# Graph attention on one chip: the last three tiles shared anew, slots added in pairs, longer fills

**Trace summary.** The page is one execution under the profiler, slowest core; times in us unless marked ns, Lnnn a source line. Parts: engine busy times, 40 slices in busy tenths (PEclk is TensorE's granted clock), DMA queues, the critical chain, the costliest instruction groups (busy, mean ns, idle before and its releaser), DMA issues.

```text
span 667.7 us, 5718 instructions; the slowest of 8 cores (637.0 to 667.7 us)
## 1 busy us (share of the span) xinstructions
PE 341.7 (51%) x1324; PEld 265.3 (40%) x1324; DVE 435.2 (65%) x1553; ACT 107.6 (16%) x307; POOL 459.4 (69%) x601
## 2 busy tenths in 40 slices
PE   5988998200000046328523944583277239235995
PEld 4766885100000035216312823372165128123874
DVE  5577989443234899199836897698859762521741
ACT  2433441120000020002002000200200020310760
POOL 3533516888785047887888888888888888888610
PEclk9988999755555559558756975695678568656998
DMA  8699749973332613334733843483333333333310
GB/s 252 201 307 356 262 158 309 282 201 95 79 97 73 252 33 83 94 84 137 295 90 85 310 126 85 106 339 89 87 101 87 92 83 98 90 89 104 87 39 12
DMA packets 27794, 97.61 MB, mean 146 GB/s; under 512 B 7041, under 2 KB 10754, under 8 KB 26978
## 3 DMA queue, kind: packets, MB, share of 16 engines
q0 software_dynamic: 15888, 44.76, 25.2%
q1 hardware_dynamic: 11282, 52.31, 22.0%
q10 hardware_dynamic: 576, 0.00, 0.0%
HBM read 87.22 MB, written 9.83 MB: 145 GB/s over the span
## 4 chain that ended last, share of the span: by engine, by line
POOL 42%; DVE 18%; issue 16%; PE 15%; DMA 6%; another core or an unknown queue 1%; ACT 1%; DVEq 1%; SPq 0%; ACTq 0%; POOLq 0%
POOL gath L443 31%; POOL gath L462 10%; PE p_h L746 9%; DVE top_v L899 6%; PE p_h L712 4%; DVE top_j L905 4%; DMA gath<-in_x_dram 4%; DMA h_rows<-gath 2%; DVE stats L852 1%; PE p_tr L700 1%; DVE key_hi L960 1%; DVE key_lo L960 1%; DVE list_lo L955 1%; DVE list_hi L955 1%
## 5 line engine op out<-in xcount | busy, mean ns | idle before, releaser
L443 POOL DMA_INDIRECT gath<-h_rows,idx x331 | 323.9, 978 | 88.6 <-issue 69.1
L746 PE MATMUL p_h<-gath,ident 128*128 128x264 f32 x820 | 236.8, 456 | 203.3 <-POOL gath L462 161.4
L746 PEld LDWEIGHTS p_h<-gath,ident 128*128 128x128 f32 x820 | 181.9, 226 | 254.7 <-POOL gath L462 172.8
L905 DVE FIND_INDEX8 top_j<-top_v,adj_t 128x8 uint32<-128x256 f32 x256 | 102.0, 420 | 15.9 <-issue 15.9
L462 POOL TENSOR_TENSOR gath<-gath 128x256 f32<-128x256 f32 x120 | 76.9, 640 | 35.0 <-ACT gath L610 32.9
L899 DVE MAX8 top_v<-adj_t 128x8 f32<-128x256 f32 x256 | 86.2, 410 | 16.7 <-issue 13.6
L1056 DVE TENSOR_TENSOR gath<-gath,p_tr 128x1024 f32<-128x1024 f32 (+4 forms) x32 | 78.0, 2480 | 5.2 <-ACT p_tr L609 4.7
L712 PE MATMUL p_h<-gath 128*128 128x264 f32 (+1 forms) x256 | 67.0, 408 | 6.9 <-ACT gath L558 6.9
L434 POOL TENSOR_SCALAR gath<-gath,rstd,nmr 128x256 f32<-128x256 f32 x64 | 35.5, 566 | 50.4 <-PE p_tr L700 36.7
L609 ACT ACTIVATE p_tr<-z 128x512 f32<-128x512 f32 x7 | 4.2, 602 | 407.8 <-DVE z L1045 407.8
L712 PEld LDWEIGHTS p_h<-gath 128*128 128x128 f32 x256 | 48.7, 200 | 15.6 <-ACT gath L558 8.1
(11 more groups left out here) (138 smaller groups left out, 278.6 us busy)
## 6 DMA issues: line engine op xcount, KB each, us to landing
adj_t<-in_adj_dram SPq DMA_DIRECT2D x6, 4096.0 KB
h_rows<-gath SPq DMA_DIRECT2D x16, 528.0 KB, 4.4
adj_t<-in_adj_dram SPq DMA_DIRECT2D x16, 512.0 KB, 16.1
gath<-in_x_dram SPq DMA_DIRECT2D x3, 2048.0 KB, 15.2
gath<-h_rows,idx POOLq DMA_INDIRECT x331
gath<-in_x_dram SPq DMA_DIRECT2D x2, 512.0 KB, 7.3
gath<-in_x_dram SPq DMA_DIRECT2D x1, 1024.0 KB, 13.1
out_dram<-o_buf SPq DMA_DIRECT2D x8, 128.0 KB
```

The source lines that it names most:

```text
L443: pool.indirect_dma_start(slots[:, row(t, s), :], None, h_rows[:, :], bass.IndirectOffsetOnAxis(ap=idx[:, t % 2, s:s + 1], axis=0)).then_i ...
L746: last = mm(p_a[t % 2], ident[:, :], rows[:, s, :], start=(first and s == 0), stop=(stop and s == n - 1))
L905: last = V.max_index(top_j[:, TOP * n:TOP * n + TOP], top_v[:, TOP * n:TOP * n + TOP], adj_t[:, t % 2, n * SEG:(n + 1) * SEG])
```

**Timings so far.**

| | before |
|---|---|
| time, median of 3 | 672.07 us (667.34 to 674.56) |
| the profiled execution | 669.24 us |
| span of its slowest core (core 3) | 667.7 us |
| spans of the other cores | 637.0 to 649.6 us |
| GpSimd busy | 459.4 us (69%) |
| DVE busy | 435.2 us (65%) |
| TensorE busy | 341.7 us (51%) |
| ACT busy | 107.6 us (16%) |
| GpSimd's share of the chain that ended last | 42% |
| TensorE's share of that chain | 15% |

**Task.**

```python
def gnn(x, adj, W, We, be, a_src, a_dst, Wr, br):      # H = 8 heads, D = 32
    h = (x @ W.T).reshape(n, H, D)
    s_src = jnp.einsum('nhd,hd->nh', h, a_src)
    s_dst = jnp.einsum('nhd,hd->nh', h, a_dst)
    attn = s_src[:, None, :] + s_dst[None, :, :] + adj[:, :, None] * We[:, 0] + be
    attn = jnp.where((adj > 0)[:, :, None], attn, -jnp.inf)
    attn = softmax(leaky_relu(attn, 0.2), axis=1)
    return jnp.einsum('ijh,jhd->ihd', attn, h).reshape(n, H * D) + x @ Wr.T + br

h = jnp.maximum(layernorm(x), 0.0)
out = x + gnn(h, adj, W, We, be, a_src, a_dst, Wr, br)
```

**Modification.** Tile 5 (`T - 3`) now has 12 slots weighed by GpSimd instead of 20, and ACT weighs 8. In tile 6, GpSimd weighs 4 slots instead of ACT. In tile 6 DVE also adds its weighed slots 4 to 15 and 16 to 35 in pairs (`fold`), so TensorE adds 6 and 10 there instead of 12 and 20. Between the later gathers of tile 7, fills stand where GpSimd weighed. The fills, those of tiles 0 and 1 too, are 320 elements wide instead of 224. The counts on `sum_ok` are written as a function.

```diff
--- before.py
+++ after.py
@@ -34,15 +34,12 @@
 LEAD = 4
 BUSY = 14
 HOISTED = 2
-SHARE = 20
-SHARE_LATE = 4
-OWN = STRIDE - SHARE
+OWN = 20
 POOLED = 20
+POOLED_LATE = (12, 4, 0)
 LENT = 8
 ENDS = 3
-OTHERS = STRIDE - POOLED
-ACT_SUM = 4 if OTHERS > OWN else 3
-NG = ACT_SUM + POOLED // 4
+NG = 8
 FIRST = 36
 SHARE_FIRST = 8
 STEP = 4
@@ -170,7 +167,7 @@
         begin = sb("begin", [P, T + 1])
         end = sb("end", [P, T])
         lap_i = sb("lap_i", [P, LAP], I32)
-        idle = sb("idle", [P, 224])
+        idle = sb("idle", [P, 320])
         lap_n = sb("lap_n", [P, LAP])
         lap_key = sb("lap_key", [P, LAP], U32)
         crowded = sb("crowded", [P, T])
@@ -227,15 +224,34 @@
 
         def own(t):
 
-            return STRIDE - (SHARE_LATE if t == T - 2 else SHARE)
-
-        def scaled(t):
-
-            return STRIDE if t >= T - 2 else OTHERS
+            return STRIDE - POOLED_LATE[1] if t == T - 2 else OWN
+
+        def pooled(t):
+
+            return POOLED if t < T - 3 else POOLED_LATE[t - T + 3]
+
+        def others(t):
+
+            return STRIDE - pooled(t)
 
         def shared_before(t):
 
-            return sum(scaled(i) - own(i) for i in range(t)) // STEP
+            return sum(others(i) - own(i) for i in range(t)) // STEP
+
+        def half(s0, s1):
+
+            return (s0 + s1) // 2
+
+        def summed(t, s):
+
+            if s < GS:
+                return 1
+            if s < own(t):
+                return 2
+            after = (others(t) - s - 1) // STEP if s < others(t) else (STRIDE - s - 1) // STEP
+            if s < others(t):
+                return 4
+            return NG if after == 0 else 3 + (others(t) > own(t)) + pooled(t) // STEP - after
 
         def x_at(n):
 
@@ -301,6 +317,7 @@
         a_ok = sem("a_ok")
         g_ok = sem("g_ok")
         filled = sem("filled")
+        late_ok = sem("late_ok")
         sum_ok = sem("sum_ok")
         first_in = sem("first_in")
         part_z = sem("part_z")
@@ -445,12 +462,8 @@
 
             def wait_free(t, s):
 
-                if t == T - 2:
-                    if s in (0, GS):
-                        pool.wait_ge(sum_ok, NG * t + (1 if s < GS else 2))
-                elif s in (0, GS, OWN) or s >= OTHERS and (s - OTHERS) % STEP == 0:
-                    pool.wait_ge(sum_ok, NG * t + (1 if s < GS else 2 if s < OWN else ACT_SUM if s < OTHERS
-                                                   else ACT_SUM + 1 + (s - OTHERS) // STEP))
+                if s == 0 or summed(t, s) > summed(t, s - 1):
+                    pool.wait_ge(sum_ok, NG * t + summed(t, s))
 
             def due(j):
 
@@ -478,14 +491,18 @@
                     gather(t, s, head_in[t % 2][lap_part(s)] if s < LAP else first_in if t == T - 1 and s < FIRST else rows_in[t % 2])
                     if t == 0 or t == 1 and s < STRIDE - LENT:
                         space(STRIDE * t + s)
+                    if t == T - 1 and 2 * pooled(T - 3) - LENT <= s < STRIDE - LENT and s % 2 == 1:
+                        space(2 * STRIDE - LENT + (s - 2 * pooled(T - 3) + LENT) // 2)
                     j = s - STRIDE + LENT
-                    if 0 < t < T - 1 and j >= 0 and due(j):
+                    if t > 0 and j >= 0 and due(j):
                         if j * POOLED < STRIDE:
                             pool.wait_ge(d_ok, 2 * t - 1)
-                        weigh_pooled(t - 1, OTHERS + j * POOLED // STRIDE)
+                        weigh_pooled(t - 1, others(t - 1) + j * POOLED // STRIDE)
                     j = s + LENT
-                    if t > 1 and j < STRIDE and due(j):
-                        weigh_pooled(t - 2, OTHERS + j * POOLED // STRIDE)
+                    if t > 1 and j < STRIDE and due(j) and j * POOLED // STRIDE < pooled(t - 2):
+                        weigh_pooled(t - 2, others(t - 2) + j * POOLED // STRIDE)
+            for n in range(LENT * POOLED // STRIDE, pooled(T - 2)):
+                weigh_pooled(T - 2, others(T - 2) + n)
 
             longest = pool.value_load(plan[0:1, T - 1:T], min_val=0, max_val=SLOTS)
             for s in range(STRIDE, SLOTS):
@@ -612,7 +629,7 @@
                     act.wait_ge(sum_ok, NG * (t - 1) + 3)
                 A(lap_cells[:, :, D], z[:, STRIDE * H:], ACT.Exp, scale=-1.0).then_inc(d_ok, 1)
                 act.drain()
-                weigh_shared(t, own(t), scaled(t), a_ok)
+                weigh_shared(t, own(t), others(t), a_ok)
 
             def weigh_shared(t, s0, s1, done):
                 for s in range(s0, s1):
@@ -756,9 +773,9 @@
                 pe.wait_ge(d_ok, 2 * t + 1)
                 add(t, slots[:, at:at + LEAD, :], first=True)
                 pe.wait_ge(w_ok, 3 * t + 1)
-                add(t, slots[:, at + LEAD:at + GS, :]).then_inc(sum_ok, 1)
+                add(t, slots[:, at + LEAD:at + (half(LEAD, GS) if t == T - 2 else GS), :]).then_inc(sum_ok, 1)
                 pe.wait_ge(w_ok, 3 * t + 2)
-                add(t, slots[:, at + GS:at + own(t), :]).then_inc(sum_ok, 1)
+                add(t, slots[:, at + GS:at + (half(GS, own(t)) if t == T - 2 else own(t)), :]).then_inc(sum_ok, 1)
                 pe.wait_ge(w_ok, 3 * t + 3)
                 pe.wait_ge(d_ok, 2 * t + 2)
                 with pe.If(longest > SHORT):
@@ -768,16 +785,17 @@
                         add(t, lap_slots[:, 0:MID - STRIDE, :]).then_inc(sum_ok, 1)
                 with pe.Else():
                     add(t, lap_slots[:, 0:SHORT - STRIDE, :]).then_inc(sum_ok, 1)
-                for s in range(own(t), scaled(t), STEP):
+                for s in range(own(t), others(t), STEP):
                     pe.wait_ge(a_ok, shared_before(t) + (s - own(t)) // STEP + 1)
-                    last = add(t, slots[:, at + s:at + s + STEP, :], stop=(s + STEP == STRIDE))
-                if scaled(t) > own(t):
-                    last.then_inc(sum_ok, NG - 3 if scaled(t) == STRIDE else 1)
-                for s in range(scaled(t), STRIDE, STEP):
-                    if s == OTHERS + ENDS * STEP and t + 3 < T:
+                    last = add(t, slots[:, at + s:at + s + STEP, :])
+                if others(t) > own(t):
+                    last.then_inc(sum_ok, 1)
+                for s in range(others(t), STRIDE, STEP):
+                    if s == others(t) + ENDS * STEP and t + 3 < T:
                         turn_end(t + 3)
-                    pe.wait_ge(g_ok, POOLED * t + s - OTHERS + STEP)
-                    add(t, slots[:, at + s:at + s + STEP, :], stop=(s + STEP == STRIDE)).then_inc(sum_ok, 1)
+                    pe.wait_ge(g_ok, sum(pooled(i) for i in range(t)) + s - others(t) + STEP)
+                    add(t, slots[:, at + s:at + s + STEP, :], stop=(s + STEP == STRIDE)).then_inc(
+                        sum_ok, summed(t, s) - (summed(t, s - STEP) if s > others(t) else 3 + (others(t) > own(t))))
 
             def sums_in_parts():
 
@@ -1065,6 +1083,12 @@
                 wait_lap(v, t, len(LAP_ENDS))
                 v.wait_ge(rows_in[t % 2], 16 * (STRIDE - LAP) * (t // 2 + 1))
 
+            def fold(t, s0, s1, done):
+
+                at, n = row(t, s0), half(s0, s1) - s0
+                V.tensor_tensor(slots[:, at:at + n, :], slots[:, at:at + n, :], slots[:, at + n:at + 2 * n, :],
+                                ALU.add).then_inc(done, 1)
+
             def attend(t, longest):
                 v.wait_ge(masked, t + 1)
                 with v.If(longest > SHORT):
@@ -1075,8 +1099,16 @@
                 with v.Else():
                     score(t, SHORT)
                 v.wait_ge(p_ok, t + 1)
-                for s0, s1, done in ((0, LEAD, lead_ok), (LEAD, GS, w_ok), (GS, own(t), w_ok)):
-                    weigh_slots(t, s0, s1, done)
+                if t < T - 2:
+                    for s0, s1, done in ((0, LEAD, lead_ok), (LEAD, GS, w_ok), (GS, own(t), w_ok)):
+                        weigh_slots(t, s0, s1, done)
+                else:
+                    weigh_slots(t, 0, LEAD, lead_ok)
+                    v.wait_ge(d_ok, 2 * t + 1)
+                    for n, (s0, s1) in enumerate(((LEAD, GS), (GS, own(t)))):
+                        weigh_slots(t, s0, s1, late_ok)
+                        v.wait_ge(late_ok, n + 1)
+                        fold(t, s0, s1, w_ok)
                 if t > 0:
                     settle(t - 1)
 
```

**Outcome.** Change in run time: -1.6%.

| | before | after |
|---|---|---|
| time, median of 10 | 668.12 us (664.45 to 679.99) | 659.16 us (651.55 to 684.59) |
| ratio after to before | | 0.984, 95% interval 0.980 to 0.989 |
| the profiled execution | 669.24 us | 660.01 us |
| its slowest core | core 3, 667.7 us | core 5, 658.1 us |

The changed kernel is 1.6% faster. The medians in this document are of all executions, those in which the cores of one die ran over 1% longer than the others too; the ratio and its interval are of the rest alone. The page of the profile after, of core 5: the span, the chain that ended last, and the groups of the search and of the fills.

The account below looks back on a forecast made before the run. The prediction took TensorE's queue to bound the end and DVE, held up between gathers, the part before tile 2. From 672 us it took 8.5 for the end and 3 for longer openings: 660.5 us, range 652 to 668.

Parts of the forecast that it names:

- a shorter end: In the last three tiles, tile 7's adds start near 626 us instead of 636.5; 8.5 us gained in the sum.
- the longer fills in the first two tiles: In tiles 0 and 1, longer openings between gathers let DVE do more than they delay it; 3 us gained.
- TensorE's queue bounds the end: From tile 5 on, TensorE waits for GpSimd's weighings, then adds tiles 6 and 7 late; an earlier tile 6 gains 8 to 9 us.
- the forecast had put 2.5 us for it: At the start of tile 7's 50 adds on TensorE, a half clock loses some 2.5 us of the gain.
- a fill grows by 0.13 us: On GpSimd, each fill grows from 298 ns by about 0.13 us, 72 times, some 9 us.
- GpSimd isn't the bound in the first tiles: GpSimd idles before tile 2, so DVE, held up between gathers, is the bound: 36 us idle before its index search.
- the longer openings: Between gathers, longer fills let DVE do as much more as they delay it and a little beyond: 0 to 6 us gained.
- The way to slower: Fills' 9 us fall on DVE in full and a half clock in tile 7 eats half the end's gain: 677 us.

**Why the prediction was right in its sum and wrong in its terms.**

The forecast was 660.5 us, as 8.5 us from a shorter end and 3 us from the longer fills in the first two tiles. The changed kernel took 659.16 us against 668.12. The sum fits by luck: it starts from 672 us for the kernel before, which then took 668.12, so it counted on 11.5 us where 9.0 came, and the gain came from the term that was taken for small.

**The main cause.** The gain came from the fills of tiles 0 and 1, 320 elements wide instead of 224. With the long fills alone the kernel took 659.75 us, with the new sharing alone 666.37 us, and the kernel before on the same chip 666.49 us. Core 3 shows it most clearly: it took 653.9 to 673.8 us in each of 12 executions with fills of 224, and 650.1 us or less in 17 of 19 with fills of 320. With the short fills the other engines of some of cores 0 to 3 (three in the profile of before, two in that with the sharing alone) were held up while GpSimd gathered for tiles 0 and 1: they stood idle between their instructions, mostly with nothing in the profile that they waited for. In the profile of before, tile 0's scores began at 241 us on core 3 and at 187 to 195 us on the cores free of it, and core 3 was the slowest. After the change it began at 189 us. With fills of 16 elements cores 0 to 3 were all held up in the profile and took 662 us or more in each of six executions, and the kernel took 682.09 us. Why an engine is held up at all was not found.

**That TensorE's queue bounds the end, so that starting tile 6 24 us earlier saves 8 to 9 us of the kernel's time.** This step failed. The mechanism worked: the queue is gone, and from tile 5's scores to the end cores 0, 4, 6 and 7 took 7 to 11 us less. But it was worked out on core 3, the slowest in the profile of before, and that core gained nothing at its end, nor did core 5, the slowest after. Core 1, the slowest in four of eight executions of the kernel before, did gain 5 us there, but with the sharing alone core 3 was the slowest in all four executions. On core 5 the stretch was 138.2 us before and 138.0 after (138.2 to 140.3 in three profiles without the sharing, 137.8 and 138.0 in the two with it and fills of up to 320). Its tile 7 has 24 extra gathers, and DVE waited for the last one: 8 fills of tile 7 lengthened by 0.8 us each made the stretch 5.9 us longer. On core 3 it was 127.2 and 128.0 us, and 128.1 with the sharing alone. There ACT was held up during the gathers past slot 40, which follow one another with nothing between them. Its 64 operations for the first part of tile 7 took 13.7 us on core 4, without a gap, and on core 3 from 593.9 to 617.0 us. With the sharing alone ACT stood idle there for 9.0 us in the same way. Core 4 after the change:

```profile
...
593.08 13.67 ACT L637 ACTIVATE gath<-gath 128x32 f32<-128x32 f32 x64
...
```

The waits of core 3 after the change, 590 to 640 us:

```profile
...
ACT gath L637 <- issue: 8.1, 12, 1.1
...
```

and part of the timeline of core 3:

```profile
...
604.66 0.32 ACT L637 ACTIVATE gath<-gath 128x32 f32<-128x32 f32 x1 [0.43 <-issue]
606.10 0.32 ACT L637 ACTIVATE gath<-gath 128x32 f32<-128x32 f32 x1 [1.12 <-issue]
607.54 0.32 ACT L637 ACTIVATE gath<-gath 128x32 f32<-128x32 f32 x1 [1.12 <-issue]
...
617.07 15.79 PE L763 MATMUL p_h<-gath,ident 128*128 128x264 f32 x56 [3.29 <-ACT gath L637]
...
```

TensorE waited for these slots, and its granted clock was 0.50, the lower of its levels (1.2 GHz), from 610 to 620 us after that idling. The 56 records took 15.8 us. On core 3 before the change it had been 1.00 from 616 us to the end, and the last 95 records took 21.4 us, 0.225 us each. At that pace 56 would take 12.6 us, so the queue that the change removed had also kept the clock up, and losing it cost an estimated 3.2 us (the forecast had put 2.5 us for it). That the rest of the missing gain on core 3 is ACT's idle time is read from the trace; no experiment took that idle time away.

**That a fill grows by 0.13 us, 9 us in all.** Mis-sized. A fill of 320 takes 378 ns and one of 224 takes 298: 0.08 us, 72 times, is 5.8 us. The forecast had raised the 298 ns in proportion to the width, but fills of 16 took 130 ns and fills of 1280 took 1180, so some 0.12 us of each fill, an estimate from these four, doesn't grow with the width. The 5.8 us are a cost of the slowest core of after: core 5 took 649.5 us on average in the kernel before, 657.2 us when only the fills were made long, and 650.7 us with the sharing alone. Core 4 took 639.8 and, with the long fills alone, 645.5 us. So that GpSimd isn't the bound in the first tiles was true only of held-up cores; on these two the fills come through whole.

**That the longer openings let DVE do 0 to 6 us more.** Right in direction and too small: it put 3 us where the long fills alone brought 6.7 us, their own cost already taken off. It took the hold-up for a steady slowdown in proportion to the opening between gathers. But with the same fills, in the same execution, DVE stood idle for 36.1 us before its index search on core 3, 28.6 on core 1, 5.7 on core 2 and under 4 us on core 0 and cores 4 to 7. The longer fills made it rarer that a core is held up at all.

**The way to slower, that the fills fall on DVE in full, 677 us.** It did not come about in the middle case. But the hold-up still occurs: of 19 executions with 320-wide fills in tiles 0 and 1, four had one of cores 0 to 3 as the slowest, at 674 to 683 us; of 12 with 224-wide fills all had.

**What to carry to other kernels.**

When one core of eight is the slowest by 3%, compare its stages with those of the others before costing a change on it: what makes it slow may be a trouble of its own (here 50 us late at tile 0's scores, of which 28 reached the end), and once that is mended another core, with another bound, sets the time. Cost each step on both. Where GpSimd issues many small gathers, the space between them is a parameter in its own right; measure it by itself, apart from a new sharing of the work.

**What the runs showed of the hardware.**

- The hold-up is not DVE's alone. While GpSimd gathered, DVE, ACT and TensorE all started operations late on held-up cores, with nothing, or a late semaphore, in the profile as what they waited for: DVE with gaps of 0.3 to 1.6 us, ACT (on core 3, in the last tile) with gaps of 0.41 and 1.12 us, TensorE with one matmul in 3.3 us. The gather itself still took 0.95 us. The Trainium skill, SBUF — State Buffer, section "SBUF: two separate sides", states that on the engine side only the port pair shared by DVE and GpSimd contends, and that TensorE and ACT never wait on anyone there. By that rule the shared port isn't what holds ACT and TensorE, and the trace, with ACT gaps of 1.12 us, asks for a cause outside SBUF's ports, if it is one cause for all three engines. Which one was not settled; the fetching of instructions and the passing of semaphores are both open, and neither was tried.
- Only cores 0 to 3 were held up in the first 300 us in the six profiles here. In the six executions with fills of 16, they took 662.0 us and more, cores 4 to 7 at most 640.0 us.
- The hold-up outlasted the gathers. With the long fills alone, core 0's last gather before a pause began at 222.7 us, and TensorE ran freely again only from 229.6 us.
